# The root of the message table's sums of squares, on GpSimd as a power of one half instead of ScalarE's square root

## What was changed

The square root of ScalarE is taken out. A memory of one 0.5 per partition is filled once on GpSimd, and per batch GpSimd raises the scaled sums to that power (128 partitions x 64 elements, 128 x 32 in the last batch) and signals `root`. The instruction stands in GpSimd's program behind the row copies and gathers of the batch's tiles. ScalarE waits on `root` before its tanh as it did.

```diff
@@ tables
+        halves = s.sb("halves", [P, 1])
@@ block.gpsimd
             p = chain(pool, own_pool)
+            p(pool.memset(halves[:], 0.5))
@@ block.gpsimd, for k in range(BATCHES), behind the tiles' copies and gathers
                     gather(2 * i)
                     gather(2 * i + 1)
+                pool.wait_ge(m2_ready, k + 1)
+                pool.tensor_tensor(u_nrm[:, q, 1, 0:n], m2[:, q, 0:n], halves[:].unsqueeze(2).to_broadcast([P, n, R * H]), ALU.pow).then_inc(root, 1)
                 pool.wait_ge(tanh_done, k + 1)
@@ block.scalar
                     n, q = i - k * BATCH + 1, k % 2
-                    act.wait_ge(m2_ready, k + 1)
-                    act.activation(u_nrm[:, q, 1, 0:n], m2[:, q, 0:n], ACT.Sqrt).then_inc(root, 1)
                     act.wait_ge(root, k + 1)
                     act.activation(th[:, q, 0:n], u_nrm[:, q, 1, 0:n], ACT.Tanh, scale=0.1).then_inc(tanh_done, 1)
```

## The computation

```python
def exp_map_zero(v, c=C):
    norm = jnp.maximum(jnp.linalg.norm(v, axis=-1, keepdims=True), MIN_NORM)
    t = np.sqrt(c) * norm
    return jnp.tanh(t) * v / t

...
h_t = log_map_zero(h_hyper)
h_src_t = h_t[src]
...
    msg_t = msg_t + jnp.einsum('ei,hio->eho', xr, rel_weight[r])
msg_h = exp_map_zero(msg_t)
...
nsq = jnp.sum(msg_h * msg_h, axis=-1)
lam = 2.0 / (1.0 - C * nsq + EPS)
```

## The kernel as it stood

| what | value |
|---|---|
| time, median of 3 runs | 1801.71 us (1795.4 to 1806.41) |
| profiled execution, its own time | 1809.14 us |
| profiled execution, span | 1807.2 us |
| busy share PE / DVE / ACT / POOL | 73% / 82% / 47% / 57% |
| from 86 to 256 us of the span (170 us): PE / DVE / ACT / POOL busy | 86.4 / 118.3 / 109.6 / 80.7 us |

### Its profile

How to read it: one execution, slowest core, us unless ns; L and a number is a source line. 1 busy time by engine, 2 the same in 40 slices (tenths; PEclk the granted TensorE clock), 3 DMA queues, 4 the chain that set the end, 5 groups by cost and what they waited for, 6 DMA issues and landing times. The chain is left out here.

```text
span 1807.2 us, 33910 instructions
## 1 busy us (share of the span) xinstructions
PE 1328.3 (73%) x9910; PEld 1076.4 (60%) x9917; DVE 1486.8 (82%) x3361; ACT 858.2 (47%) x1704; POOL 1027.6 (57%) x1124
## 2 busy tenths in 40 slices
PE   2354526787887787887877777777777777688987
PEld 1122215666666666666666666666666664278977
DVE  6467755799999999999899999999999978845555
ACT  3765643454445545544455554445555443213540
POOL 1164347777777777777777777777777730000000
PEclk9687865699989999999899999999999978989989
DMA  4265566655566566565656566666666642900000
GB/s 106 13 238 209 240 264 172 176 172 172 173 176 173 176 174 177 172 175 169 175 165 176 173 177 174 176 177 173 181 180 175 176 97 96 371 1 2 2 2 19
DMA packets 95725, 279.91 MB, mean 155 GB/s; under 512 B 33626, under 2 KB 37695, under 8 KB 90870
## 3 DMA queue, kind: packets, MB, share of 16 engines
q0 software_dynamic: 56640, 165.84, 34.3%
q1 hardware_dynamic: 34786, 110.86, 16.2%
q10 hardware_dynamic: 4128, 1.05, 0.4%
HBM read 192.96 MB, written 84.71 MB: 154 GB/s over the span
## 5 line engine op out<-in xcount | busy, mean ns | idle before, releaser
L863 POOL DMA_INDIRECT att_ring<-message_table,l_msg_col x864 | 931.8, 1078 | 277.5 <-issue 260.3
L896 PE MATMUL att_part<-att_val,att_oh 128*128 128x265 f32 x1728 | 500.4, 438 | 184.6 <-ACT att_oh L1008 145.6
L896 PEld LDWEIGHTS att_part<-att_val,att_oh 128*128 128x128 f32 x1728 | 345.8, 210 | 278.8 <-ACT att_oh L1008 197.9
L961 ACT CAST att_windows<-att_cnt 128x500 f32 x405 | 232.5, 574 | 581.7 <-PE att_cnt L916 571.0
L886 PE MATMUL att_xd<-l_node,att_ohT 128*128 x1728 | 249.0, 289 | 32.3 <-issue 26.5
L1083 DVE TENSOR_TENSOR att_val<-att_ring,att_ex 128x1056 f32<-128x1056 f32 x216 | 269.7, 1249 | 0.9
L886 PEld LDWEIGHTS att_xd<-l_node,att_ohT 128*128 128x128 f32 x1728 | 221.7, 201 | 40.3 <-issue 40.1
L916 PE MATMUL att_cnt<-att_cell_h,att_lane_h 128*128 128x100 bf16 x1620 | 221.3, 268 | 0.0
L1072 DVE TENSOR_TENSOR g_sums<-g_sums,att_part 128x265 f32 x432 | 183.2, 424 | 39.9 <-PE att_part L896 26.8
L916 PEld LDWEIGHTS att_cnt<-att_cell_h,att_lane_h 128*128 128x128 bf16 x1620 | 145.5, 116 | 34.6 <-issue 9.4
L1008 ACT CAST att_oh<-att_oh 128x512 f32<-128x512 bf16 x216 | 142.8, 662 | 11.1 <-PE att_part L896 11.1
(11 more groups left out here) (354 smaller groups left out, 1808.2 us busy)
## 6 DMA issues: line engine op xcount, KB each, us to landing
matrix<-att_windows SPq DMA_DIRECT2D x81, 525.0 KB
message_table<-tab_row SPq DMA_DIRECT2D x25, 1476.0 KB, 6.1
tail_matrix<-matrix SPq DMA_DIRECT2D x8, 1950.0 KB, 17.2
att_ring<-message_table,l_msg_col POOLq DMA_INDIRECT x864, 3.5
tail_matrix<-matrix SPq DMA_DIRECT2D x2, 1975.0 KB, 27.6
att_brk<-breaks SPq DMA_DIRECT2D x27, 64.5 KB
rows<-prep_f SPq DMA_DIRECT2D x2, 816.0 KB
prep_w<-in_L_gnn_rel_weight ACTq DMA_DIRECT2D x2, 512.0 KB, 6.9
```

Source lines behind the costliest of these rows:

```text
L863: pool.indirect_dma_start(out=ring[:, t % RING, j, :], out_offset=None, in_=g.msg_dram[:, :], in_offset=bass.IndirectOffsetOnAxis(ap=g.msg ...
L896: m = pe.matmul(part[j][:, 0:OUTC], oh32[:, p % 2, 2 * j + h, :], val[:, p % 2, 2 * j + h, :], start=(h == 0), stop=(h == 1))
L961: act.copy(windows[:, bass.ds(at, BANKW)], cnt[r % 2][:, 0:BANKW]).then_inc(evacuated, 1)
```

## Forecast, written ahead of the run

The prediction took a loop of waits, no engine full, to bind the table stage. Power 39 us less 20 us freed, about 19 us net, plus 7 us for order gave +26 us: 1828 us, range 1800 to 1885 us.

## Measured

New time over old: 1.0691, so slower.

The changed kernel takes 1924.84 us in the median (1921.91 to 1928.87, 4 runs), against 1798.56 us for the kernel before in the same comparison. The ratio is 1.0691 with a 95% interval of 1.0659 to 1.0722: about 124 us slower by the ratio (the two medians are 126 us apart). The forecast was 1828 us, with 1800 to 1885 us as the range.

A forecast was written before the change was run, and what follows sets the result against it.

The forecast's parts named there:

- The length of the power: Table stage, GpSimd: a power guessed at 3 us, ten times a plain product, 39 us over 13 batches.
- The range: Whole kernel: 1800 to 1885 us, called open upwards because the power's length is a guess.
- the power lies on the path: Table stage: the power on GpSimd comes in place of the path's freed work, about 19 us net, all carried to the end.
- What the change frees: Table stage, ScalarE: root and both table loads of a batch go, about 1.55 us per batch, 20 us over 13.
- No table load but the first is left: Table stage, ScalarE: only tanh then asks for its own table, so both loads of a batch go.
- The order: Table stage, batches with gathers: tanh, next square and VectorE wait for GpSimd issuing gathers; 10 us less about 3, 7 us.
- The prediction's strongest way to a faster kernel: Table stage: power about 0.7 us, 2.86 us gap about 0.8 us shorter per batch, slack hides gathers; about 1792 us.

## Looking back

### Why the prediction was wrong

The main cause of the slowdown is the length of the power itself. GpSimd takes 10.5 us to raise 128 x 64 numbers to a power, 10.15 us in the mean of 13 batches, 131.9 us in all. With the power replaced by a plain product in the same place, with all the same waits, the kernel took 1799.93 us, no different from the kernel before beyond the noise (ratio 0.9989, 0.9965 to 1.0013); with the power made twice it took 2058.8 us (one run), 134.0 us above the changed kernel's 1924.84 us. The start of attention's first gather, which needs the finished table, moves likewise: 261.3 us with the product, 387.9 us with one power, 519.7 us with two.

Point by point:

- **The length of the power: the step that failed.** The prediction had no row of a power and guessed ten times a plain product, 3 us, 39 us over 13 batches. It is 35 times the product (10.15 us against 0.29), 132 us. This one term was too small by 93 us; the forecast of 1828 us missed by 97 us.
- **The range shared the guess.** The upper end of 1885 us left room for a power of about 7 us, and nothing measured bounded the length there.
- **That the power lies on the path was right.** Sums of one batch, root, tanh, next square and next sums form a loop in which each waits for the one before, although GpSimd was idle for about half of the stage and ScalarE for a third of it. GpSimd's idle time could hold none of it: 128.1 us of arithmetic were worth 124.9 us, and 131.8 us more were worth 134.0 us.
- **What the change frees was sized too high.** The prediction took 1.55 us per batch, 20 us. With root and loads off ScalarE and only a product on VectorE put in their place, the kernel was 9.0 us faster (5.8 to 12.4); with that product's 2.8 us added back, about 12 us. The gap ahead of VectorE's first sum did shrink from 2.86 to 1.23 us, but VectorE's wait at the reciprocal, for GpSimd's chain, grew from 8.9 to 12.8 us, and the full 2.86 us stood only 8 times in 13 batches.
- **No table load but the first is left, as reckoned.** ScalarE's 26 loads in this stage became one. The Trainium skill, ScalarE: Activation LUTs, Table sets: the hidden batching unit, has the cheap functions, copy among them, in every table set; by that rule a copy between two tanhs needs no load. The trace agrees, and shows the same of the squares: ScalarE has 38 instructions fewer, 13 roots and 25 loads. The same page, What ACT_TABLE_LOAD costs, states about 1283 ns for a load and about 1380 ns for a drain, 2.66 us for a switch of sets. The load has 1283 ns here too, but in the kernel before only 1.31 us lay between the root's end at 128.02 and the tanh's start at 129.33, so no drain of that length stood there.
- **The order was sized about right.** The prediction took 7 us for the tanh's now standing behind GpSimd's copies and gathers. With the root left on ScalarE and made to wait for that point alone, the kernel was 4.9 us slower (0.7 to 8.8).
- **The prediction's strongest way to a faster kernel** wanted a power of about 0.7 us. Even a product of 0.29 us in that place gave no gain that can be told from none.

The sum by measured terms: 131.9 for the power, 4.9 for the order, 11.8 off for what is freed, 125 us; measured were about 124 us. The two small terms are uncertain by some 4 us each, so the agreement is closer than they warrant.

### What to carry to other kernels

An instruction that no row of the profile shows has no price, and a multiple of a cheap operation on the same engine is no estimate of it: on GpSimd a power cost 35 times a product of the same shape. Before one is put into a loop of waits, it should be timed once alone, or the range left as wide as that ignorance is; here the stage had 89 us of GpSimd idle time (80.7 busy of 170), and the power, standing between two dependent steps of other engines, could use none of it. To take pairs of table loads out is worth less than their length (25 loads of 1.28 us and 13 roots, 35.4 us of ScalarE, brought about 12 us), since the loads ahead of the wait were mostly hidden already.

### What the runs showed of the hardware

GpSimd's power costs about 160 ns per element and partition (5413 ns at 32 elements, 10523 ns at 64), and it varies little: 10523 to 10588 ns from the median to the longest. Its product costs about 1.7 ns per element (238 ns at 32, 293 ns at 64), so the power is some 90 times dearer per element. All this is for f32 and an exponent of 0.5; no other was run. The Trainium skill, GPSIMD Engine Reference, Elementwise — side-by-side cycle accounting, measures 4497 ns for an add of 2048 elements; that is 2.2 ns each, an estimate worked out from the page's figure. The product here is of that order, and the power, at 160 ns, is not. ScalarE's square root of the same 128 x 64 numbers is 0.26 us, 1.54 us with its table load, a seventh of the power.
